# Gathers of 127 rows instead of 128 in a fused graph layer

### Which function is being tuned?

```python
# x: 3125 x 64, 103125 edges sorted by dst, edge features 103125 x 32
x_t = _mlp2(x, W1n, b1n, W2n, b2n)          # node MLP
e_t = _mlp2(edge_attr, W1e, b1e, W2e, b2e)  # edge MLP
msgs = x_t[src] * e_t * dp_scale
aggregated = jax.ops.segment_sum(msgs, dst, num_segments=num_nodes)
# residual, layer norm; then the second layer:
msum = jax.ops.segment_sum(h[src], dst, num_segments=n)
deg = jax.ops.segment_sum(jnp.ones(src.shape, h.dtype), dst, num_segments=n)
h_N = msum / jnp.maximum(deg, 1.0)[:, None]
out = jnp.concatenate([h, h_N], axis=1) @ W.T + b   # then residual, layer norm
```

### Which lines change?

Each tile holds 127 edges and one padded row. The gather reads and writes partitions 0 to 126 only; the last partition of `xg` is zeroed once at the start. The 103125 edges then need 813 tiles in 204 groups (the last group has one tile; before it had two of 806 tiles in 202 groups). The host arrays are laid out to match, and all other operations keep their 128 partitions.

```diff
--- before.py
+++ after.py
@@ -17,6 +17,7 @@
 SLOPE = 0.1
 TILES = 4
 GROUP = TILES * P
+ROWS = 127
 SLOTS = 2
 RING = 4
 SPAN = 20
@@ -47,7 +48,7 @@
     NP = BLKS * P
     GROUPS = src_cols.shape[1] // TILES
     ITERS = GROUPS // SLOTS
-    LAST = up(n_edges, P) - (GROUPS - 1) * TILES
+    LAST = up(n_edges, ROWS) - (GROUPS - 1) * TILES
     LOOPS = GROUPS // RING - 1
     NWIN = up(N, WINDOW)
     MC = D + 1
@@ -394,8 +395,8 @@
         def gather_group(table, index, rows, landed, g, j):
             for k in range(tiles_of(g)):
                 nc.gpsimd.indirect_dma_start(
-                    out=rows[:, j, k, :], out_offset=None, in_=table[:, :],
-                    in_offset=bass.IndirectOffsetOnAxis(ap=index[:, j, k:k + 1], axis=0)).then_inc(landed[j], 16)
+                    out=rows[0:ROWS, j, k, :], out_offset=None, in_=table[:, :],
+                    in_offset=bass.IndirectOffsetOnAxis(ap=index[0:ROWS, j, k:k + 1], axis=0)).then_inc(landed[j], 16)
 
         @block.gpsimd
         def _(pool):
@@ -838,6 +839,7 @@
             nc.vector.memset(ones_col[:, :], 1.0)
             nc.vector.memset(zero_col[:, :], 0.0)
             nc.vector.memset(msg[:, :, :, :], 1.0)
+            nc.vector.memset(xg[:, :, :, :], 0.0)
             nc.vector.memset(eps_sb[:, :], EPS).then_inc(zeroed, 1)
             nc.vector.memset(aggT[:, :], 0.0)
 
@@ -1127,6 +1129,7 @@
 
                 dve.wait_ge(near_done, EARLY_PAIRS)
                 nc.vector.memset(g_msg[:, :, :, :], 1.0)
+                nc.vector.memset(g_xg[:, :, :, :], 0.0)
                 link(nc.vector.memset(aggT[:, :], 0.0))
                 g_setup(1)
 
@@ -1158,18 +1161,25 @@
     N, D = x.shape
     E, FE = edges.shape
     n_pad = up(N, P) * P
-    groups = up(up(E, GROUP), SLOTS) * SLOTS
-    e_pad = groups * GROUP
+    groups = up(up(E, TILES * ROWS), SLOTS) * SLOTS
+    tiles = groups * TILES
+    e_pad = tiles * ROWS
 
     x_pad = np.zeros((n_pad, D), x.dtype)
     x_pad[:N] = x
 
-    src_pad = np.zeros(e_pad, src.dtype)
-    src_pad[:E] = src
-    dst_pad = np.full(e_pad, PAD_DST, dst.dtype)
-    dst_pad[:E] = dst
-    ea_pad = np.zeros((e_pad, FE), edges.dtype)
-    ea_pad[:E] = edges
+    src_flat = np.zeros(e_pad, src.dtype)
+    src_flat[:E] = src
+    src_pad = np.zeros((tiles, P), src.dtype)
+    src_pad[:, :ROWS] = src_flat.reshape(tiles, ROWS)
+    dst_flat = np.full(e_pad, PAD_DST, dst.dtype)
+    dst_flat[:E] = dst
+    dst_pad = np.full((tiles, P), PAD_DST, dst.dtype)
+    dst_pad[:, :ROWS] = dst_flat.reshape(tiles, ROWS)
+    ea_flat = np.zeros((e_pad, FE), edges.dtype)
+    ea_flat[:E] = edges
+    ea_pad = np.zeros((tiles, P, FE), edges.dtype)
+    ea_pad[:, :ROWS] = ea_flat.reshape(tiles, ROWS, FE)
     ea_t = np.ascontiguousarray(ea_pad.reshape(groups, TILES, P, FE).transpose(1, 3, 0, 2).reshape(TILES * FE, groups * P))
     arrays = {
         "x_nat": x_pad, "x_t": np.ascontiguousarray(x_pad.T),
```

### Where does the old version spend its time?

The page is one execution under the profiler, slowest core; times in us unless marked ns, Lnnn a source line. Parts: engine busy times, 40 slices in busy tenths (PEclk is TensorE's granted clock), DMA queues, the critical chain, the costliest instruction groups (busy, mean ns, idle before and its releaser), DMA issues.

```text
span 1179.9 us, 21990 instructions
## 1 busy us (share of the span) xinstructions
PE 888.7 (75%) x5857; PEld 684.4 (58%) x5857; DVE 723.9 (61%) x2634; ACT 258.0 (22%) x873; POOL 817.0 (69%) x835
## 2 busy tenths in 40 slices
PE   3688877777678887777888777787767878775697
PEld 1466665555456665565566555565545656653597
DVE  2576666666666666666666666666666666665754
ACT  1322222222222122222122222122222121221320
POOL 6177777777777777777777777777777777774400
PEclk7577877989986778889677888878898677888699
DMA  3211111111111111111111111111111111112000
GB/s 84 43 40 40 39 39 38 41 39 37 39 39 38 39 39 39 39 40 39 37 39 40 39 37 39 40 39 40 39 39 37 39 38 39 41 38 46 1 13 19
DMA packets 67569, 45.05 MB, mean 38 GB/s; under 512 B 27986, under 2 KB 54162, under 8 KB 67479
## 3 DMA queue, kind: packets, MB, share of 16 engines
q0 software_dynamic: 25792, 26.46, 11.6%
q1 hardware_dynamic: 38385, 17.03, 5.5%
q10 hardware_dynamic: 3366, 1.23, 0.4%
HBM read 43.04 MB, written 1.62 MB: 38 GB/s over the span
## 4 chain that ended last, share of the span: by engine, by line
POOL 29%; issue 26%; PE 23%; DMA 9%; DVE 8%; ACT 3%; DVEq 1%; POOLq 0%; ACTq 0%
POOL xg L396 28%; PE ps L687 7%; DMA xg<-xt_table,idx 6%; PE ps L678 5%; PE ps L770 4%; PE ps L668 3%; DVE msg L917 2%; DMA rows_i<-dst_rows 2%; PE ps L694 2%; ACT hT L515 2%; DVE A L938 1%; PE ps L644 1%; DVE oh_key L928 1%; DVE oh_lo L927 1%; DVE oh_rel L929 1%
## 5 line engine op out<-in xcount | busy, mean ns | idle before, releaser
L396 POOL DMA_INDIRECT xg<-xt_table,idx x806 | 778.8, 966 | 278.0 <-issue 231.0
L678 PE MATMUL ps<-w2e_bd,hT 128*128 128x128 f32 x1616 | 285.0, 330 | 138.4 <-ACT hT L515 138.4
L678 PEld LDWEIGHTS ps<-w2e_bd,hT 128*128 128x128 f32 x1616 | 240.8, 229 | 181.6 <-ACT hT L515 181.4
L687 PE MATMUL ps<-oh_key,oh_lo 128*128 128x500 bf16 x808 | 254.9, 447 | 94.6 <-DVE oh_rel L929 94.5
L928 DVE TENSOR_SCALAR oh_key<-iota_k,keyf 128x500 bf16<-128x500 f16 x808 | 319.4, 395 | 0.0
L514 ACT ACTIVATE hT<-ps,b1e_up 128x256 f32<-128x256 f32 x202 | 95.6, 473 | 777.2 <-PE ps L668 777.2
L917 DVE TENSOR_TENSOR msg<-ps,xg 128x256 f32<-128x256 f32 x202 | 85.8, 425 | 279.0 <-issue 163.8
L927 DVE TENSOR_SCALAR oh_lo<-iota_k,keyf 128x128 bf16<-128x128 f16 x808 | 234.1, 290 | 0.0
L687 PEld LDWEIGHTS ps<-oh_key,oh_lo 128*128 128x128 bf16 x808 | 76.6, 114 | 172.8 <-DVE oh_rel L929 104.4
L668 PEld LDWEIGHTS ps<-ea,w1e_bd 128*128 128x128 f32 x808 | 145.1, 225 | 47.4 <-issue 24.2
L668 PE MATMUL ps<-ea,w1e_bd 128*128 128x128 f32 x808 | 144.0, 309 | 8.9 <-issue 8.9
(11 more groups left out here) (90 smaller groups left out, 266.0 us busy)
## 6 DMA issues: line engine op xcount, KB each, us to landing
ea<-ea_t SPq DMA_DIRECT2D x202, 64.0 KB
xg<-xt_table,idx POOLq DMA_INDIRECT x806
xt_table<-xt_sb ACTq DMA_DIRECT2D x3, 256.0 KB, 2.6
out<-x_sb SPq DMA_DIRECT2D x4, 160.0 KB
xT<-x_t SPq DMA_DIRECT2D x1, 512.0 KB, 12.0
x_sb<-x_nat SPq DMA_DIRECT2D x1, 480.0 KB, 4.5
rows_i<-dst_rows ACTq DMA_DIRECT2D x1, 404.0 KB
src_sb<-src_cols SPq DMA_DIRECT2D x1, 404.0 KB, 16.7
```

Of the source, the lines that this page charges most:

```text
L396: nc.gpsimd.indirect_dma_start(out=rows[:, j, k, :], out_offset=None, in_=table[:, :], in_offset=bass.IndirectOffsetOnAxis(ap=index[:, j, ...
L678: mm = nc.tensor.matmul(ps_e[sl][:, a * P:(a + 1) * P], hT[:, sl, part, a, :], w2e_bd[:, :], start=False, stop=(a == 1 and part == 1))
L687: mm = nc.tensor.matmul(ps_a[sl], oh_lo[:, sl, k, :], oh_key[:, sl, k, :], start=(k == 0), stop=(k == TILES - 1))
```

### How fast was the old version?

| | before |
|---|---|
| time, median of three | 1182.96 us |
| span of the profiled execution | 1179.9 us |
| GpSimd busy (share of span) | 817.0 us (69%) |
| TensorE matmul busy | 888.7 us (75%) |
| VectorE busy | 723.9 us (61%) |
| ScalarE busy | 258.0 us (22%) |
| granted TensorE clock | 0.819 |

### What happened to the run time?

The kernel now needs 109.7% more time.

The changed kernel takes 2485.2 us (median of four, 2481.47 to 2486.3) against 1183.43 us: 2.097 times the time of before, 95% interval 2.092 to 2.103.

A forecast was written before the change was run, and what follows sets the result against it. The prediction took GpSimd's gathers to bound the edge loop: seven more gathers (8.9 us) and a memset (0.5 us) add 9.4 us to 1183, about 1192.5. Predicted 1193 us, range 1080 to 1240.

The forecast's parts named there:

- GpSimd's gathers set the pace of the loop: Edge loop: GpSimd sets the pace, one gather costing 1.271 us; TensorE and VectorE have room, so their extra group hides.
- a gather costs the same with one row less: Gathers in the edge loop: cost taken per instruction, median 944 ns; one row of 128 fewer saves at best 7 ns.
- the spread over engines was the danger: Gather's DMA: 127 rows on one engine land some 2.5 us later, hidden if engines take turns; otherwise near 2200 us.
- a clearly dearer gather: Rival for the edge loop's gathers: 127 rows on one DMA engine make each clearly dearer; chance 0.2.
- Seven gathers more for 8.9 us: Edge loop: the change adds seven gathers on GpSimd's path, 7 x 1.271 = 8.9 us.
- the tail behind the last gather stays: After the last gather: the tail's time stays as before, adding nothing to the sum.
- the opening stays, but for half a microsecond of a new memset: Opening: VectorE's new memset of 1024 elements delays TensorE's first matmuls, counted as 0.5 us.
- The forecast way to faster: GpSimd describes 127 rows for fewer engines faster: 1.15 us per gather, kernel near 1095 us; faster given 0.32.

### Why was the prediction wrong?

**That GpSimd's gathers set the pace of the loop: right.** They did before and do now, with a fixed 0.3 us of issue before each and no wait for another engine. From the first gather to the last the changed kernel took 2343.8 us, and its gathers' busy time (2098.9 us) and the 0.3 us before each fill that stretch.

**That a gather costs the same with one row less: wrong, and this is the step that failed.** The prediction took the cost as fixed per instruction, at most some nanoseconds per row, from a profile in which all gathers had 128 rows. The median gather went from 944 to 2552 ns, and this is the main cause: with the gathers alone put back to 128 rows, and the 127-edge layout, 813 gathers and 204 groups kept, a gather took 944 ns and the kernel 1168.8 us instead of 2485.2. A gather costs GpSimd by the number of entries that each DMA engine gets, and that depends on the divisors of the row count: 128 fit 16 engines with 8 rows each, 127 is a prime and all rows go to one. The packets fit this (16 of 8 rows before; after, 8 packets for all 127 rows, and 120 small ones that fit as many fillers on each of the 15 other engines), though the records don't name the engine. As all engines seem to get the same number, a cost by the total of entries can't be told from one by the entries of each. Gathers cut to other counts follow it: 126 rows (14 x 9) 996 ns, 124 rows (4 x 31) 1291 ns, 113 rows (a prime) 2362 ns, about 13.2 ns per entry. That 113 rows cost more than twice what 126 do rules out a cost by rows or by the bytes that they hold. The Trainium skill ("DMA: Bandwidth & Descriptors", section "Why a DMA increments its semaphore by 16 and not by 1") says that the largest number of engines up to 16 is taken that divides the outer size, with 127 partitions on one; the packets of this case agree for gathers with 128, 127, 126, 124 and 113 rows.

**That the spread over engines was the danger: right in kind, wrong in place.** The prediction named it and priced only the moving of the data: some 2.5 us later landing, hidden by four groups of buffers, or 2200 us if all gathers fell on one engine. The moving did grow by about that: a gather of 127 rows landed 6.5 us after GpSimd began on it, 2.55 of them GpSimd's own, one of 126 rows 2.5 us after, with 1.0 of GpSimd's own, so 2.4 us more; and GpSimd waited for none of it. What made the kernel longer was GpSimd's own time for describing the transfer. The changed kernel's very first gather, with none ahead of it, took 2.79 us, and its first packet started 0.69 us after GpSimd was done with it; gathers of 124 rows, whose data were spread over four engines, still took 1291 ns. The prediction gave a clearly dearer gather 0.2 and left it out of the range, although GpSimd had nothing to spare: every nanosecond on a gather is paid 813 times, 1608 ns of them 1307 us. It knew where 127 rows might go and had no row on what describing them costs, which was reason for a long upper side. Which engines took turns, and so whether one engine would have been a limit, stayed untested.

**Seven gathers more for 8.9 us: right.** With 128-row gathers in the new layout the stretch from first to last gather was 1031.9 us against 1023.1.

**That the tail behind the last gather stays: wrong by 6 us.** It took 109.5 us instead of 103.3. From the last gather to TensorE's first work for the norms it was 13.8 us instead of 7.9, with a gather 1.6 us longer and TensorE at a granted clock of 0.50 instead of 0.95.

**That the opening stays, but for half a microsecond of a new memset: wrong, by 27 us.** The first gather started at 26.3 us instead of 53.5. Two more groups made the load of the destination rows 102 partitions instead of 101, and 101 is a prime: VectorE had waited 21.6 us for that load, whose packets went one after another until 26.4 us, where those of the 102 were done at 5.8. In the kernel before, with this load alone split into 96 and 5 partitions, the first gather started at 26.9 us and the kernel took 1158.5 us against 1189.9 (ratio 0.976, interval 0.970 to 0.981). The 101 showed in the profile of before, as the partitions of the instruction that waited, and the prediction didn't look at what else the group count sizes.

**The forecast way to faster, fewer engines described in less time, had the sign reversed.** The prediction had a gather every 1.15 us for it; it came every 2.886 us. The entries per engine count, and fewer engines mean more of them.

### What carries over to other kernels?

Before the partition or row count of a DMA is changed, find the largest number up to 16 that divides it: 128, 112 and 96 have 16, but 127, 113 and 101 have 1 (112 wasn't run here). A gather that must bring fewer useful rows should still bring 128 and waste the rest; in this kernel one wasted row in each tile cost seven more gathers, 8.8 us, and leaving it out of the transfer 1.3 ms. Look at the counts that follow from a size as well: a load of 101 partitions cost this kernel 27 us in its opening, and cutting it into 96 and 5 gave them back.

### What did the runs show that was not expected?

DMA engines that get no rows of a gather don't seem to be left alone: the packets fit as many 4-byte entries for each of them as the used ones get rows (120 packets more per gather with 127 rows, and 7.6 KB; with 128 rows there are none). The queue's share of the engines rose from 11.6% to 32.6% while it brought fewer useful bytes per gather.

A long gather also stretches operations of VectorE that never touch it. In the changed kernel's timeline:

```profile
1001.97 2.67 POOL L397 DMA_INDIRECT xg<-xt_table,idx  x1 [0.30 <-issue]
...
1002.30 0.34 DVE L930 TENSOR_SCALAR oh_key<-iota_k,keyf 128x500 bf16<-128x500 f16 x1
...
1002.72 2.02 DVE L930 TENSOR_SCALAR oh_key<-iota_k,keyf 128x500 bf16<-128x500 f16 x1
...
1013.51 2.68 POOL L397 DMA_INDIRECT xg<-xt_table,idx  x1 [0.30 <-issue]
...
1013.85 0.34 DVE L930 TENSOR_SCALAR oh_key<-iota_k,keyf 128x500 bf16<-128x500 f16 x1
...
1014.27 2.02 DVE L930 TENSOR_SCALAR oh_key<-iota_k,keyf 128x500 bf16<-128x500 f16 x1
```

The same comparison takes 0.34 us or 2.02 us, and the long one that starts at 1014.27 ends at 1016.29, with the gather that ends at 1016.19. Of the 816 comparisons, 406 took over 0.6 us; each of them started inside a gather and ended 0.10 to 0.15 us after it. Before the change none of 808 took that long. Their mean rose from 395 to 952 ns, and VectorE's busy time from 723.9 to 1178.6 us for nearly the same work. The Trainium skill ("SBUF — State Buffer", section "Who interferes with whom") has VectorE and GpSimd share a pair of ports by an exclusive lock: when VectorE's instruction uses its second pair of ports, as a tensor_scalar can, whoever comes first keeps the other out for its whole instruction. The ends of the 406 long comparisons agree with it, but others that ran wholly inside a gather took only 0.34 us (the ones at 1002.30 and 1013.85), so here the gather didn't keep VectorE out from its start, and no run isolated the lock. It cost nothing, as VectorE had room, but busy time of VectorE in this profile is partly waiting.
